# Four early loads under way at a time, and a moved sign pass, count and spread, in a fused graph aggregation and mixture of experts

## What was changed

The queue's first loads pass through a function `load`. From the fifth to the fourteenth, a load is issued only once the load four places before it has landed. The second adjacency piece goes ahead of the third x piece. ScalarE's four sign passes go from ticks 2, 4, 4, 7 to -1, 2, 4, 4. Its high part of the last weight quarter goes from tick 13 to 14, where it stands behind the joined group's count, and TensorE's spread and ScalarE's copy of it go from tick 19 to 21.

```diff
+SPLIT_HIGH_AT = (-1, -1, 10, 14)
...
-SIGNS_AT = (2, 4, 4, 7)
+SIGNS_AT = (-1, 2, 4, 4)
 COUNT_JOINED_AT = 14
 INVERSE_AT = 12
-SPREAD_AT = 19
+SPREAD_AT = 21
 TICKS = 100
 OTHERS_AFTER = 7
+IN_FLIGHT = 4
+FIRST_LOADS = 14
...
+            under_way = []
+
+            def load(to, source, landed):
+
+                if IN_FLIGHT <= len(under_way) < FIRST_LOADS:
+                    sp.wait_ge(under_way[-IN_FLIGHT], 16)
+                sp.dma_start(to, source).then_inc(landed, 16)
+                under_way.append(landed)
+
             def load_adj(s, source):
...
-                sp.dma_start(arrived(s), source).then_inc(adj_landed[s], 16)
+                load(arrived(s), source, adj_landed[s])
...
-                sp.dma_start(x_landing(k), one_piece(x_all, k, D).rearrange("p (c e) -> p c e", e=D * ROW_PAIR)).then_inc(x_landed[k], 16)
+                load(x_landing(k), one_piece(x_all, k, D).rearrange("p (c e) -> p c e", e=D * ROW_PAIR), x_landed[k])
 
             load_x(0)
-            for k in range(X_CHUNKS):
-                if 0 < k < X_CHUNKS - 1:
+            load_adj(0, one_piece(adj_shared, 0, UNIT))
+            load_x(1)
+            for k in range(1, X_CHUNKS):
+                if k > 1 and k + 1 < X_CHUNKS:
                     load_x(k + 1)
                 load_adj(k, one_piece(adj_shared, k, UNIT))
-                if k == 0:
-                    load_x(1)
+                if k == 1:
+                    load_x(2)
...
-                for k, at in enumerate(SPLIT_AT):
+                for k, at in enumerate(SPLIT_HIGH_AT):
                     if t == at:
                         w_high(k)
```

## What the kernel has to compute

```python
x = x + _L0_gnn_ref(_layernorm(x), adj)                # x: 4096 x 256, adj: 4096 x 4096
x = x + _L0_ffn_ref(_layernorm(x)[None], ...)[0]
# _L0_gnn_ref(cur, incidence_m)
mask = incidence_m > 0
head = mask / max(sqrt(sum(mask * mask, axis=-1)), EPS)
inc = incidence_m + head
return (inc @ cur) / sum(inc, axis=-1)
# _L0_ffn_ref: 8 experts
gate_logits = softmax(x @ W_gate + b_gate)
thresholds = sigmoid(x @ W_thr + b_thr) * 0.25
adapted = gate_logits - thresholds
weights = adapted * (adapted >= 0), divided by their sum
ex_out = einsum('td,edf->etf', x, W_exp) + b_exp
return einsum('etf,te->tf', ex_out, weights)
```

## Baseline

| what | value |
|---|---|
| median of 3 runs | 117.02 us (115.95 to 117.13) |
| the profiled execution's own time | 117.15 us |
| its span, slowest core | 115.6 us |
| spans of all cores | 112.4 to 115.6 us |
| TensorE busy | 104.4 us (90%) |
| VectorE busy | 89.5 us (77%) |
| ScalarE busy | 61.5 us (53%) |
| GpSimd busy | 33.3 us (29%) |
| DMA traffic | 15.94 MB, mean 138 GB/s |

### Its profile

One profiled execution on the slowest core, in us unless ns is written; L12 is line 12 of the kernel. 1 busy time (PEld: TensorE's weight loads), 2 busy tenths in 40 slices (PEclk: granted clock), 3 DMA queues, 4 the chain that ended last, 5 costly groups with the idle time before them and its releaser, 6 DMA issues.

```text
span 115.6 us, 2451 instructions; the slowest of 8 cores (112.4 to 115.6 us)
## 1 busy us (share of the span) xinstructions
PE 104.4 (90%) x767; PEld 95.1 (82%) x767; DVE 89.5 (77%) x171; ACT 61.5 (53%) x122; POOL 33.3 (29%) x54
## 2 busy tenths in 40 slices
PE   3969699696999999999979799999999999999980
PEld 1328799686999999999979699989898899888870
DVE  1468999698999576298799799689999891677882
ACT  4257999189999999793999502531440011101100
POOL 6345564247136058309042500005300200010000
PEclk9999999999999999999999999999999999999998
DMA  1999997738499999999500000000000002000101
GB/s 26 250 232 247 349 303 274 276 89 332 145 252 346 300 262 333 333 333 363 234 30 0 6 3 0 0 3 6 0 0 0 0 0 96 3 0 0 45 0 45
DMA packets 6109, 15.94 MB, mean 138 GB/s; under 512 B 1072, under 2 KB 1608, under 8 KB 6096
## 3 DMA queue, kind: packets, MB, share of 16 engines
q1 hardware_dynamic: 6096, 15.79, 44.2%
HBM read 15.26 MB, written 0.52 MB: 137 GB/s over the span
## 4 chain that ended last, share of the span: by engine, by line
PE 34%; ACT 20%; DMA 17%; issue 11%; POOL 7%; DVE 7%; ACTq 1%; DVEq 0%; SPq 0%; POOLq 0%
PE bank L1073 15%; DMA adj_in<-adj_shared 8%; ACT x_in L530 8%; DMA adj_in<-adj_late 6%; PE bank L994 5%; ACT adj_hi L521 5%; PE bank L996 5%; PE bank L995 5%; ACT xn_hi L532 4%; DMA x_in<-x_all 3%; POOL b_parts L467 2%; POOL agg_sum L481 1%; PE bank L998 1%; PE bank L999 1%; DVE stats L682 1%
## 5 line engine op out<-in xcount | busy, mean ns | idle before, releaser
L994 PE MATMUL bank<-xn_hi,adj_hi 128*128 128x258 f32 x128 | 37.0, 289 | 4.3 <-DVE xn_lo L687 4.3
L996 PE MATMUL bank<-xn_hi,adj_lo 128*128 128x258 f32 x128 | 36.1, 282 | 0.0
L995 PE MATMUL bank<-xn_lo,adj_hi 128*128 128x256 f32 x128 | 36.0, 281 | 0.0
L994 PEld LDWEIGHTS bank<-xn_hi,adj_hi 128*128 128x128 f32 x128 | 24.1, 189 | 5.6 <-issue 5.3
L998 PE MATMUL bank<-xn_hi,mask 128*128 128x258 f32 x96 | 27.1, 282 | 0.0
L999 PE MATMUL bank<-xn_lo,mask 128*128 128x256 f32 x96 | 27.0, 281 | 0.0
L995 PEld LDWEIGHTS bank<-xn_lo,adj_hi 128*128 128x128 f32 x128 | 24.2, 189 | 0.3
L996 PEld LDWEIGHTS bank<-xn_hi,adj_lo 128*128 128x128 f32 x128 | 24.2, 189 | 0.0
L521 ACT ACTIVATE adj_hi<-adj_in 128x1024 fp32r<-128x1024 f32 (+1 forms) x19 | 17.4, 918 | 11.4 <-DMA adj_in<-adj_shared 5.6
L701 DVE TENSOR_TENSOR adj_lo<-adj_in,adj_hi 128x1024 fp32r<-128x1024 f32 (+1 forms) x19 | 20.0, 1052 | 3.4 <-ACT adj_hi L521 3.4
L999 PEld LDWEIGHTS bank<-xn_lo,mask 128*128 128x128 f32 x96 | 18.1, 189 | 0.0
(11 more groups left out here) (98 smaller groups left out, 133.4 us busy)
## 6 DMA issues: line engine op xcount, KB each, us to landing
adj_in<-adj_late SPq DMA_DIRECT2D x8, 512.0 KB, 11.9
x_in<-x_all SPq DMA_DIRECT2D x5, 512.0 KB, 7.1
adj_in<-adj_shared SPq DMA_DIRECT2D x5, 512.0 KB, 8.4
x_in<-w_exp SPq DMA_DIRECT2D x4, 512.0 KB, 13.1
x_in<-x_all SPq DMA_DIRECT2D x6, 256.0 KB, 6.0
adj_in<-adj_shared SPq DMA_DIRECT2D x6, 256.0 KB, 7.5
x<-x_own SPq DMA_DIRECT2D x1, 512.0 KB, 10.7
out<-x SPq DMA_DIRECT2D x4, 128.0 KB, 2.2
```

Source lines behind the costliest of these rows:

```text
L994: nc.tensor.matmul(agg[g][:, 0:DX], a_hi, x_hi, start=start, stop=False)
L995: nc.tensor.matmul(agg[g][:, 0:D], a_hi, x_lo, start=False, stop=False)
L996: mm = nc.tensor.matmul(agg[g][:, 0:DX], a_lo, x_hi, start=False, stop=stop)
```

## Timing with the edit

The kernel now needs 1.7% more time.

| | before | after |
|---|---|---|
| median of 5 executions each | 116.72 us (115.38 to 117.13) | 119.72 us (117.64 to 119.91) |
| ratio to before | | 1.017, 95% interval 1.010 to 1.024 |

The change made the kernel slower; 116.1 us had been forecast, in a range of 114.7 to 117.5 us.

The account below looks back on a forecast made before the run. The prediction took loads to pace the start and TensorE to be busy almost without a break from about 32 us. Loads gain 0.6 us, the joined group 0.3 us: 117.0 - 0.6 - 0.3 = 116.1 us, range 114.7 to 117.5 us.

Parts of the forecast that it names:

- The start is paced by the loads, and what is lost there reaches the end: Before about 32 us TensorE's idle times come from xn_lo and transfers; gains or losses there reach the end.
- A limit on loads removes no byte, makes them land in order with less sharing, and is worth 0.3 us: TensorE's later gaps (1.02 and 1.25 us) hang on bytes ahead of two 512 KB loads; ordered landing gains 0.3 us.
- The second adjacency piece ahead of the third x piece is worth 0.3 us: Shortens ScalarE's 1.32 us wait; VectorE's queue lets TensorE's 0.92 us gap shrink by only some 0.3 us.
- The wait for inv_diag goes: TensorE's 0.86 us wait ahead of the spread goes: count about 0.95 us earlier, spread 1.2 us later in order.
- The early sign pass moves the drain of the first groups: First sign pass (1.15 us) ahead of ScalarE's counts delays their drain as much; TensorE's turn waits about 0.55 us.
- the 0.3 us forecast: Net gain for the joined group: inv_diag wait gone, new turn wait added, 0.85 us wait for last signs stays.
- The strongest way to the other side: Four 256 KB loads underfill queues, 512 KB pieces land about 1 us later, plus turn's wait: 118.3 us.

## Afterwards

### Why the prediction was wrong

**Main cause.** The kernel became slower because the first fourteen loads may no longer be under way more than four at a time. With the sign pass, the count and the spread put back and only the limit and the new order of loads left, the kernel took 118.05 us against 116.69 us (ratio 1.012, 1.006 to 1.018). With everything of the change kept but eight loads allowed instead of four, it took 116.65 us, the time of before (ratio 1.001, 0.997 to 1.005). From eight to four, all else kept, the mean span of the cores that kept their clock (a mean clock of 0.99 or more, over all executions) went from 113.43 to 115.10 us. Four loads of 256 KB are 1.05 MB. They took 4.7 to 5.0 us from issue to landing (the medians on the slowest core with the loads alone changed), so the queue moved 1.05 MB / 4.7 to 5.0 us, or 210 to 223 GB/s. Measured from 9 to 13 us were 209 GB/s on that core and a mean of 222 GB/s. Before, with 6.4 loads under way, it was 286 GB/s there and 331 GB/s in the next 4 us. With eight allowed the sum is 2.10 MB / 6.0 to 6.7 us, or 313 to 350 GB/s, which bounds no longer (298 and 329 GB/s measured). In the changed kernel the first 512 KB adjacency piece then was taken up at 22.6 us instead of 20.4 us, and TensorE ended its last matmul at 112.5 instead of 110.6 us.

The Trainium skill, in "DMA: Bandwidth & Descriptors", section "Anatomy of one DMA — SWDGE (gpsimd) path", says of loads issued from GpSimd that each has a fixed part besides its data, mostly for the receipt that the last byte has landed, which the semaphore waits for. The loads here are issued from SyncE. At the 286 GB/s of before, 1.05 MB take 3.7 us, and the loads took 4.7 to 5.0 us; that is in line with such a part, but no run here separates the receipt from the data.

Point by point:

- *The start is paced by the loads, and what is lost there reaches the end.* Right in kind: 2.2 us at the first 512 KB piece became 1.9 us at the last matmul. But not all of it has to arrive: with the loads alone changed, 2.3 us there became 1.2 us at the end.
- *A limit on loads removes no byte, makes them land in order with less sharing, and is worth 0.3 us.* This is the step that failed, in its sign: with the loads alone changed it cost 1.3 to 1.4 us (118.05 against 116.69 us, and 115.18 against 113.85 us as the mean span of the cores that kept their clock), and 1.7 us in the changed kernel, measured against eight loads. Its first half was true: 256 KB adjacency loads did land 4.9 us after their issue instead of 7.5 us. But the bytes have to be moved by a given time, and for that not the time of one load counts but how many bytes are under way during it. The trace before could have raised the doubt: to keep its 286 GB/s, four loads of 256 KB have to land within 3.7 us each, and on its slowest core only the first two loads did (3.0 and 3.2 us; the median of x was 6.0 us). It could not have settled it, since a load lands sooner when fewer are under way: with the 6.0 us the sum is 175 GB/s, with the 3.0 us 350 GB/s, and 4.7 to 5.0 us is what came of it.
- *The second adjacency piece ahead of the third x piece is worth 0.3 us.* Not resolved. With the swap and no limit the ratio was 0.995 (0.989 to 1.002), without the swap, with the same sign pass, count and spread, 0.995 (0.991 to 0.999); the mean span of the cores that kept their clock was 113.47 and 113.66 us, each known to 0.2 us.
- *The wait for inv_diag goes.* Right: it was 0.6 to 1.1 us on the cores and is gone. With the count and the spread moved alone the stretch from the sign count to TensorE's last matmul fell from 51.5 to 50.8 us; the cores that kept their clock had a mean span of 113.45 us, against 113.99 us, and the time of the slowest core, 0.998 (0.995 to 1.002), doesn't resolve it.
- *The early sign pass moves the drain of the first groups (what ScalarE does for their results, from the counts on) by 1.15 us and makes the turn (TensorE's transposes of the same groups' normalised rows) wait 0.55 us.* The mechanism was right and the sizes were off. The pass also waits for its own load, up to 1.4 us with this move alone and 2.27 us in the changed kernel, so the counts came 1.7 us later with it alone; yet the turn waited only 0.26 us, and 0.22 us for adj_lo came on top. Moved alone it made the slowest core later, 117.48 against 116.70 us (ratio 1.005, 1.001 to 1.009), and the cores that kept their clock not at all (113.97 against 113.99 us). All three moves together gave 116.27 against 116.69 us, and 113.66 against 113.85 us on those cores, near the 0.3 us forecast. The parts don't add up to it, though: they gain 0.5 and 0.0 us alone. Both take away the same wait for inv_diag (the early pass alone leaves 0.27 us of it), and the early pass brings waits of its own, up to 0.5 us. So the net came out near the forecast by a sum that was not the one in the forecast.
- *The strongest way to the other side: four loads of 256 KB don't fill the queues, 512 KB pieces land 1 us later, 118.3 us.* This is what happened, with 2.2 us in place of 1 at the piece; slower by over 1% had been given a chance of only 0.09.
- What no step held: the clock. In the profiled execution of the changed kernel TensorE's clock fell for some microseconds on three cores, and these had the spans 118.3, 117.3 and 116.4 us, against 113.2 to 115.9 us for the other five. In three of the five executions of the changed kernel the slowest core was one whose clock had fallen, which goes some way from the ratio of 1.017 to the 3.0 us between the medians. Not all the way: in the longest of the five, 119.91 us, the slowest core had a clock of 1.000 and took 118.4 us. No trace shows why.

### What to carry to other kernels

A limit on loads under way is a limit on bandwidth: bytes under way divided by the time from issue to landing. Before setting the limit, work out from the DMA rows how soon the loads under way would have to land to keep the rate that the stage uses, and compare that with the landing times measured. They get shorter with fewer loads under way, but here by less than the number did (4.0 loads instead of 6.4, and the rate fell from 286 to 208 GB/s), so shorter landing times after the change are no sign of a gain. Two changes that remove the same wait don't add up. When an operation is moved forward in an in-order engine, ask first when its own input lands, since all behind it waits too.

### What the runs showed of the hardware that was not expected

**The clock of single cores fell behind stretches in which TensorE had waited, and with the early sign pass it did so more often.** TensorE of core 0 in the changed kernel, by stretches of 2 us; the third column from the end is the granted clock.

```profile
60.00:62.00 2.00, 1.18 (x11) 0.98 (x9) 1.79 (x7) 2.00 (x3) 0.00 (x0) 1.00 0.00 0
62.00:64.00 2.00, 1.64 (x37) 1.46 (x37) 2.00 (x3) 2.00 (x5) 1.69 (x2) 1.00 0.00 0
64.00:66.00 2.00, 1.96 (x11) 2.00 (x12) 2.00 (x4) 0.94 (x1) 1.77 (x3) 0.66 0.03 8
66.00:68.00 2.00, 2.00 (x12) 2.00 (x11) 2.00 (x6) 0.91 (x2) 0.32 (x1) 0.50 0.00 0
68.00:70.00 2.00, 2.00 (x18) 2.00 (x18) 1.44 (x2) 0.60 (x1) 0.00 (x0) 0.98 0.00 0
```

Its single matmuls there, and one after the clock was back:

```profile
64.04 0.36 PE L1008 MATMUL bank<-xn_hi,adj_hi 128*128 128x258 f32 x1 [0.21 <-DVE adj_lo L715]
...
65.81 0.42 PE L1008 MATMUL bank<-xn_hi,adj_hi 128*128 128x258 f32 x1
66.03 0.41 PE L1009 MATMUL bank<-xn_lo,adj_hi 128*128 128x256 f32 x1
...
68.49 0.28 PE L1008 MATMUL bank<-xn_hi,adj_hi 128*128 128x258 f32 x1
68.61 0.28 PE L1009 MATMUL bank<-xn_lo,adj_hi 128*128 128x256 f32 x1
```

From 60 us on TensorE was idle for 1.00 us, ran the sign count (matmuls of 2 columns) and was idle for another 0.21 us. Then the granted clock was 0.50, which is 1.2 GHz instead of 2.4, and matmuls followed each other after 0.22 us instead of 0.12 us. From the sign count to the last matmul this core took 52.75 us, where the cores that kept their clock had up to 51.7 us: some 1.1 us lost. Core 6 shows the same at 62 to 68 us, behind a 1.4 us wait, and core 1 at 28 to 34 us, behind a 2.0 us wait for xn_lo. The Trainium skill, in "TensorE: Matmul & The Clock Gate", section "What's actually happening", describes a gate that lowers the clock when TensorE has been little busy and gives it back with activity; the two levels and the order of events in this trace agree with it. A wait alone doesn't decide it here: with eight loads allowed, TensorE of core 5 waited 1.42 us ahead of the sign count and 0.21 us behind it, and its clock stayed at 1.00.

How often a core or two had a mean clock of 0.979 to 0.986: with the early sign pass in 29 of 45 executions (alone 7 of 10, with count and spread 4 of 10, with the new order of loads besides 8 of 10, with eight loads allowed 5 of 10, in the changed kernel all 5), and without it in 6 of 58 (before 3 of 44, with count and spread alone 2 of 10, with the loads alone 1 of 4). That the earlier pass makes it more frequent is shown by these counts; that it does so through the longer waits around the sign count is read from two cores of one trace and wasn't tried by itself.

**Landing time grew with what was under way, and with eight allowed the rate was already that of no limit.** With four, eight and fourteen loads allowed, a mean of 4.0, 7.8 and 8.7 loads was under way from 5 to 9 us; a 256 KB adjacency load landed after 4.9, 6.9 and 7.3 us (the median of the eight cores' medians), and the mean rate from 9 to 13 us was 208, 298 and 297 GB/s. Without the limit, too, a load waits for its place to be free, and more than 8.7 were not reached in this stretch.
